# Row scores one slot later in an attention pipeline: a lead of six slots instead of seven

## What was changed

The row scores of a head come six slots before its transposed ones, so each quad's last row maxima fall into slot 4g-3, and `maxT` moves from slot 4g-3 to 4g-2. The DMAs of the maxima keep their place in SyncE's program (slot 4g-2). As `maxT` takes position A of another slot, one q unit and one wo unit move out of its way, and two steps of the last batch's end move one slot on with the last row maxima.

```diff
-ROWMAX = -7
+ROWMAX = -6
...
-    + [("q", 0, -24, E), ("q", 1, -22, A), ("q", 2, -21, A), ("q", 3, -20, E)]
+    + [("q", 0, -24, E), ("q", 1, -23, A), ("q", 2, -21, A), ("q", 3, -20, E)]
...
-    + [("maxT", g, 4 * g - 3, A) for g in range(QUADS)]
-    + [("wo", 0, 33, E), ("wo", 1, 34, A), ("wo", 2, 34, E), ("wo", 3, 35, A)]
+    + [("maxT", g, 4 * g - 2, A) for g in range(QUADS)]
+    + [("wo", 0, 33, A), ("wo", 1, 33, E), ("wo", 2, 34, E), ("wo", 3, 35, A)]
...
             for s in range(FIRST, END):
                 slot(s)
-                if s == 16 * LAST + 9:
+                if s == 16 * LAST + 10:
                     invert_last(0, 0, 0, TT)
-                if s == 16 * LAST + 10:
+                if s == 16 * LAST + 11:
                     scale_last(0, 0, 0, TT)
...
-                if s == 16 * LAST + 9:
+                if s == 16 * LAST + 10:
                     turn_last(0, 0, 0, TT)
-                if s == 16 * LAST + 10:
+                if s == 16 * LAST + 11:
                     spread_last(0, 0, 0, TT)
```

## The program it belongs to

```python
h = layernorm(x)
q, k, v = (split_heads(h @ w + b) for ...)        # 16 heads of 16
q, k = rope(q, k)
attn = softmax(einsum("bhqd,bhkd->bhqk", q, k) * HEAD_DIM ** -0.5)
x = x + einsum("bhqk,bhkd->bhqd", attn, v) @ wo + bo      # heads joined again
h = layernorm(x)
ls, rs = absmax_scale(h, axis=2), absmax_scale(rhs, axis=0)
x = x + (round(h / ls) @ round(rhs / rs)) * ls * rs       # int8 with int32 sums
```

## The kernel as it stood

| | |
|---|---|
| timed runs, median (lowest to highest) | 1095.83 us (1094.44 to 1097.75) |
| profiled execution / its span | 1096.93 us / 1095.1 us |
| mean granted TensorE clock | 0.98 |
| busy: TensorE, VectorE, ScalarE, GpSimd | 1044.6, 856.3, 753.1, 605.9 us |
| TensorE's share of the chain that ended last | 88% |
| row maxima, VectorE (L872), 512 reductions | 616.0 us, 1218 ns each |
| TensorE's waits for row maxima at the row scores (L1179) | 7.3 us, 7 times, longest 3.0 |
| TensorE's waits for the maxima's DMA at the transposed scores (L1164) | 3.9 us, once (after 1000 us) |

### Profiler output for the unedited kernel

The page is one execution under the profiler, slowest core; times in us unless marked ns, Lnnn a source line. Parts: engine busy times, 40 slices in busy tenths (PEclk is TensorE's granted clock), DMA queues, the critical chain, the costliest instruction groups (busy, mean ns, idle before and its releaser), DMA issues.

```text
span 1095.1 us, 16576 instructions
## 1 busy us (share of the span) xinstructions
PE 1044.6 (95%) x5694; PEld 451.7 (41%) x5694; DVE 856.3 (78%) x1204; ACT 753.1 (69%) x1442; POOL 605.9 (55%) x648
## 2 busy tenths in 40 slices
PE   7579999999999999999999999999999999998986
PEld 5233333444444444444444444444444444432333
DVE  6596767788788878878887878788887888788756
ACT  2157777777677777777777777777777777776661
POOL 2271444739285574829567582947658293853141
PEclk9689999999999999999999999999999999999998
DMA  4312042323324243332324322341433233243011
GB/s 140 112 60 77 12 137 60 109 68 107 100 69 124 75 117 62 107 96 82 117 68 131 83 84 86 97 120 51 136 79 98 72 107 88 57 130 89 21 50 39
DMA packets 95078, 96.24 MB, mean 88 GB/s; under 512 B 15251, under 2 KB 90899, under 8 KB 94995
## 3 DMA queue, kind: packets, MB, share of 16 engines
q1 hardware_dynamic: 91682, 92.31, 29.4%
q10 hardware_dynamic: 3312, 2.89, 0.9%
HBM read 27.00 MB, written 8.88 MB: 33 GB/s over the span
## 4 chain that ended last, share of the span: by engine, by line
PE 88%; DVE 5%; DMA 2%; POOL 2%; ACT 1%; issue 1%; SPq 1%; DVEq 0%; POOLq 0%; ACTq 0%
PE y_acc L1197 22%; PE scoresT L1164 20%; PE scores L1179 19%; PE shared L1148 11%; PE shared L1139 10%; PE shared L1109 2%; DVE rowmax L872 1%; PE shared L1105 1%; PE shared L1132 1%; DMA yT<-recips 1%; PE scores L1252 1%; DMA xn<-in_L_attn_x_dram 1%; PE scores L1085 0%; ACT parts L585 0%; POOL xn L470 0%
## 5 line engine op out<-in xcount | busy, mean ns | idle before, releaser
L872 DVE TENSOR_REDUCE rowmax<-scores 128x2 f32<-128x1024 f32 x512 | 616.0, 1218 | 151.4 <-PE scores L1179 149.1
L640 ACT ACTIVATE probs<-scoresT 128x512 f32<-128x512 f32 x1024 | 595.8, 603 | 150.9 <-PE scoresT L1164 135.4
L1164 PE MATMUL scoresT<-q_stack,k_stack 98*128 98x512 bf16 x1024 | 389.3, 383 | 10.2 <-ACT probs L640 5.3
L1179 PE MATMUL scores<-k_stack,q_stack 96*128 96x512 bf16 x1024 | 307.9, 382 | 7.3 <-DVE rowmax L872 7.3
L1197 PE MATMUL y_acc<-probs,v_ones 128*17 128x512 f32 x2016 | 266.1, 600 | 0.0
L1164 PEld LDWEIGHTS scoresT<-q_stack,k_stack 98*128 98x128 bf16 x1024 | 98.4, 97 | 212.7 <-ACT probs L640 141.7
L1179 PEld LDWEIGHTS scores<-k_stack,q_stack 96*128 96x128 bf16 x1024 | 98.8, 99 | 113.2 <-DVE rowmax L872 18.0
L523 POOL TENSOR_TENSOR f<-x,f 128x1024 f32<-128x1024 f32 x14 | 33.4, 2386 | 154.6 <-DVE f L855 154.6
L624 ACT ACTIVATE qk<-shared,bqk 128x256 f32<-128x256 f32 x120 | 57.2, 477 | 76.7 <-PE shared L1139 76.7
L509 POOL TENSOR_SCALAR f<-f,f_inv 128x256 f32<-128x256 f32 x56 | 25.9, 482 | 119.4 <-DVE f_inv L940 119.4
L533 POOL TENSOR_TENSOR parts<-qk,cos_sb 128x512 f32<-128x512 f32 x30 | 50.2, 1673 | 54.5 <-ACT qk L624 54.5
(11 more groups left out here) (161 smaller groups left out, 951.7 us busy)
## 6 DMA issues: line engine op xcount, KB each, us to landing
q_stack<-parts SPq DMA_DIRECT2D x192, 128.0 KB
k_stack<-parts SPq DMA_DIRECT2D x186, 128.0 KB
xn<-in_L_attn_x_dram SPq DMA_DIRECT2D x16, 512.0 KB, 4.1
y_raw<-y_quad SPq DMA_DIRECT2D x120, 64.0 KB
yT<-recips SPq DMA_DIRECT2D x30, 256.0 KB
x<-in_L_attn_x_dram SPq DMA_DIRECT2D x15, 512.0 KB, 4.3
out_dram<-f SPq DMA_DIRECT2D x14, 512.0 KB, 5.2
q_stack<-maxparts SPq DMA_DIRECT2D x128, 4.0 KB, 2.6
```

The costliest lines, as they stand in the source:

```text
L640: nc.scalar.activation(probs[:, h % 8, kt, :], scoresT[kt % 2][:, :], ACT.Exp, scale=SCALE).then_inc(exp_done, 1)
L872: nc.vector.tensor_reduce(rowmax[:, g % 2, col:col + 2], scores[pair][:, :, :], AX.X, ALU.max).then_inc(rowmax_done, 1)
L1164: nc.tensor.matmul(scoresT[kt % 2][:, :], k_stack[:, b % 2, h, kt * P:(kt + 1) * P], q_stack[:, b % 2, h, :], start=True, stop=True).then_ ...
L1179: last = nc.tensor.matmul(scores[pair][:, u, :], q_stack[0:ROWS, b % 2, h, qt * P:(qt + 1) * P], k_stack[0:ROWS, b % 2, h, :], start=True, ...
```

## Expected

The prediction took TensorE to set the pace in full slots and VectorE at batch 0's first row scores. Its sum was 1095.8 - 1.2 (start) + 0.7 (last batch's waits), about 1095.3 us, range 1090.0 to 1101.0.

## Measured

Slower: a run takes 1.7% more time than it did.

The changed kernel took 1114.09 us (median of 4 runs, 1109.66 to 1117.83) against 1095.13 us for the kernel before (median of 4): a ratio of 1.017 (95% interval 1.0152 to 1.0189). The profiled execution took 1113.32 us with a span of 1110.8 us, 15.7 us more than the 1095.1 us before.

What follows compares the result with a forecast made beforehand.

Steps and rivals of the forecast that it cites:

- the maxima's slack: Turned maxima in full slots: transfers there by about 516 us, needed at 518.02, so about 2 us left.
- The way to slower that was named: One quad per batch, maxima queued behind stack transfers on SyncE, 0.9 us late, 16 times: 14 us, 1110 us; slower 0.22.
- The gain at the start: Batch 0, before the first transposed scores: one head's maxima leave, start some 2.4 us earlier; net about -1.2 us.
- VectorE is the limit there: Batch 0's first row scores: VectorE, not TensorE, sets the pace, 9.58 of 10 us busy from 60 to 70 us.
- Waits in the short slots of the last batch: Last batch, 3 us slots: waits of 0 to 0.5 us for three quads' maxima, some 0.7 us in all.
- The exchanged q and wo units: The q and wo units that change places keep their work and have room: given nothing.

## Looking back

### Why the prediction was wrong

**The main cause.** The time went up because SyncE, which issues its transfers one at a time in program order, sent the third quad's maxima too late. Turning the second quad's maxima a slot later moved the whole run of 25 transfers behind them (the next batch's q and k, the previous batch's gathered outputs, 0.6 to 0.7 us of issue each), and the third quad's maxima stand at the end of that run: in one batch issued at 539.46 us though ready at 537.28, with TensorE wanting them at 542.24. They landed about 0.7 us late there, and in each of batches 1 to 14, whose run holds all 25 transfers, TensorE stood for them, 0.4 to 3.9 us each, 15.2 us together; the span grew by 15.7. With the lead of six slots kept and only the first six q transfers of that run sent one slot earlier the kernel took 1094.44 us (ratio to the kernel before 0.999, 0.9975 to 1.0005). With the third quad's maxima sent ahead of the run's last four k transfers it took 1097.14 us (1.0014). With the lead of seven slots of the kernel before and only the six q transfers held back, and with them what SyncE issues behind them, it took 1111.71 us (1.015).

**The step that failed: one quad stood for all four.** The prediction took the maxima's slack from the second quad of a batch, issued at 512.38 us with SyncE idle ahead of it, found 2 us left in full slots, and so put the waits there at nothing; they measured 15.2 us. The third quad's slack was not worked out. In the kernel before its maxima were already held 2.8 us behind the next batch's q and k transfers (ready 529.29, issued 532.07), and the change made the run end some 3 us later against the scores: 2.8 us between issue and need in place of 5.8, where the two transfers are issued 0.6 us apart and land 2.5 to 2.9 us after issue.

**The way to slower that was named was the right one, but outside the stated range.** The prediction named, as its strongest way to slower, one quad per batch queued behind the next batch's q and k transfers on SyncE, 0.9 us late, 16 times, 14 us in all, and 1110 us; its range ended at 1101. Measured: one quad per batch, 14 times, 1.1 us on average, 15.2 us. That the sums lie so close is in part luck, as its 0.9 us came from landings of 6.0 us, the longest seen. In 13 of the 14 batches the landings took 2.4 to 3.8 us, and the issue itself came late; in one a landing took 5.5 us.

**The gain at the start was mostly lost.** The first transposed scores were to start 2.4 us earlier, as one head's row scores leave the stretch ahead of them. They started at 63.12 us against 62.69. The two executions differ by 1.1 us before that (the first transposes of the next batch at 38.82 and 37.74), so the gain was 0.65 us. The stretch from the first row scores to the first transposed ones did get 3.3 us shorter, 16.2 us (from 46.94) where it was 19.5 (from 43.22). But it began 2.6 us later: 4.5 us after the first q projection's start (46.94 less 42.44) where it was 1.9 (43.22 less 41.35), as the second q projection, which the change moves one slot forward, now ran ahead of this stretch and not in it. That VectorE is the limit there was read from 60 to 70 us, mostly behind this stretch; inside it, from 43.2 to 62.7 us, VectorE was busy 16.2 of 19.5 us.

**Waits in the short slots of the last batch** were put at 0.7 us for three quads. None is seen: the maxima of these quads landed in 1.7 us and not in the median 2.6 that the sum used. The 3.9 us at the first quad of that batch was there before and stayed.

**The exchanged q and wo units** were given nothing. At the start the moved q unit mattered, as it now runs ahead of the first row scores; what it costs by itself no run separates. In sum nothing of it can be measured: with the units in their new places and the six q transfers sent earlier the kernel is as fast as before. That run also bounds what the shorter lead gains together with these moves: nothing that can be measured (0.9975 to 1.0005).

**What stays open.** The timed runs rose by 19.0 us and spread over 8 us, the profile shows 15.7. One batch alone made 3.88 of the 15.2 us, by a landing of 5.5 us; why it took so long stays open. Such landings in more or fewer batches could make the spread, but that is not shown.

### What to carry to other kernels

Before a producer is moved closer to its consumer, look up when its transfer is issued and not only when its data is ready, for every position in the period: the slack that counts is that of the position where the issuing engine's program is fullest. A wait in an in-order DMA program delays all that stands behind it, so a step that comes a slot later shifts the transfers after it; move urgent small transfers ahead of bulk ones, or the bulk to a time when the engine is idle.

### What the runs showed of the hardware

Issuing was the scarce thing here and not bandwidth. In the stretch in which SyncE issued without a pause (changed kernel; length, busy time by engine, clock, DMA share, GB/s) the DMA engines were 47% busy:

```profile
521.33:539.46 18.13, 18.13 (x98) 8.31 (x101) 15.24 (x25) 13.91 (x28) 14.21 (x20) 1.00 0.47 139
```

Nor did the run of transfers slow the issuing by much: the two 4 KB transfers at its end took 1.20 us to issue (539.46), the two after a pause of 9.9 us took 1.14 (521.33).

The Trainium skill, "DMA: Bandwidth & Descriptors", section "Issuing engines are not separate DMA queues", calls the time that a sequencer takes to initiate a DMA "usually small relative to the DMA itself". This case differs: a 4 KB transfer took about 0.6 us to issue and landed 1.7 us after its issue began where SyncE was idle ahead of it, and the row of 0.66 us issues decided the time, as moving six of them shows (1094.44 us against 1114.09).

Small transfers landed later among large ones. The third quad's two maxima took 2.5 to 2.9 us from issue to landing near 539 us in the changed kernel, right behind the stack; with the six q transfers sent a slot earlier, where SyncE paused 1 us ahead of them (217.95), they took 1.7 to 2.1. Over batches 1 to 14 it was 2.4 to 3.8, once 5.5, against 1.7 to 2.9. The same page, section "Queues, rings and completion order", says that a transfer's semaphore increment lands only after every earlier write of that DMA engine. The later landings agree with that, but no run here tells this wait from plain queueing on the DMA engines.

A long wait cost more than itself. After TensorE had stood 3.88 us for the maxima, in the batch near 737 us, its granted clock was at the lower of its two levels, 1.2 GHz, as the stretches of the changed kernel show (0.50 in the clock column; the second stretch holds the first matmuls after the wait):

```profile
732.00:736.00 4.00, 1.28 (x8) 0.61 (x6) 3.23 (x5) 2.04 (x4) 0.00 (x0) 0.92 0.50 142
736.00:740.00 4.00, 2.84 (x7) 0.89 (x7) 1.39 (x3) 1.67 (x3) 2.88 (x5) 0.50 0.32 114
740.00:744.00 4.00, 4.00 (x18) 1.33 (x17) 1.17 (x1) 1.78 (x4) 0.00 (x0) 0.73 0.08 18
```

From the first to the fourth transposed scores of that slot took 4.94 us (737.16 to 742.10), against 2.61 (803.16 to 805.77) a batch later, where TensorE had stood 0.78 us and the matmul after it took 0.39 us instead of 0.61: another 2.3 us for that one wait.
